# A graph layer on one core: first output layer of two chunks during the drain of the edge loop, gathers written out, x plus bias on VectorE, first bias amid the node features

## The diff under test

Gathers are written out for all groups, take their indices from `src_sb` directly, and wait only for a free message buffer. x is loaded ahead of the attribute loads of the loop, and VectorE adds the bias to one tile of it per round of four steps. m1 of the first two groups follows unit 8 of the node features; later units use two PSUM banks, so that u2[0] is opened and its bias laid before the remaining units. The layer-one product of output chunks 0 and 1 is issued between the last sums, in u2; layer two takes u1. The last four window starts are read inside the last four steps, and the last match is made in the last one. One copy and one compare on VectorE become tensor-tensor operations. Not shown: a check that widens the span test when late groups touch the nodes of the two early chunks (otherwise the slow path runs), and the exchange of u1 and u2 in the output functions.

```diff
-    H1_BEFORE_M1 = UNITS - 5
+    LATE = (NG - 1) // 32 * 32
+    H1_BEFORE_M1 = 8
...
+        def h1_bank(u):
+
+            return 4 + u % 4 if u < H1_BEFORE_M1 else 6 + u % 2
...
+            sp.dma_start(z[:, :, :], x.rearrange("(t p) f -> p t f", p=P)).then_inc(x_loaded, 16)
...
-            BLOCK = UNROLL * TILES
-
-            def copy_indices(n, c):
-
-                pool.tensor_copy(idx_now[:, c, :], src_sb[:, bass.ds(n * BLOCK, BLOCK)]).then_inc(idx_ready, 1)
-
-            def gather(g, k, n, last=False):
-
-                if k % UNROLL == 0:
-                    pool.wait_ge(idx_ready, n + 1)
-                if k % UNROLL == 2 and not last:
-                    for i in range(UNROLL):
-                        if positive(n):
-                            pool.wait_ge(gathered[i], n * (16 * TILES))
-                    copy_indices(n + 1, 1 - k // UNROLL)
-                read = g - 3 if isinstance(g, int) else nc.snap(g - 3)
-                pool.wait_ge(h1_stored, 16 * UNITS)
-                if positive(read):
-                    pool.wait_ge(msg_read, read)
+            pool.wait_ge(h1_stored, 16 * UNITS)
+            for g in range(NG):
+                if g >= 4:
+                    pool.wait_ge(msg_read, g - 3)
                 for j in range(TILES):
-                    i = k % UNROLL * TILES + j
-                    pool.indirect_dma_start(msg[:, k % UNROLL, j * F:(j + 1) * F], None, h1_table,
-                                            bass.IndirectOffsetOnAxis(idx_now[:, k // UNROLL, i:i + 1], 0))\
-                        .then_inc(gathered[k % UNROLL], 16)
-
-            turn = 2 * UNROLL
-            assert NG % turn == 0
-            copy_indices(0, 0)
-            for k in range(turn):
-                gather(k, k, k // UNROLL)
-            with pool.Fori(1, NG // turn - 1) as q:
-                for k in range(turn):
-                    gather(q * turn + k, k, q * 2 + k // UNROLL)
-            for k in range(turn):
-                gather(NG - turn + k, k, NG // UNROLL - 2 + k // UNROLL, last=(k >= UNROLL))
-
-            pool.wait_ge(x_loaded, 16)
-            pool.wait_ge(bias_loaded, 64)
-            for t in range(NTILES):
-                last = pool.tensor_tensor(z[:, t, :], z[:, t, :], o2_bias[:, :], ALU.add)
-            last.then_inc(xb_ready, 1)
...
+                if edge and s == 0:
+                    act.wait_ge(banks_open, 2)
+                if not edge or s + 1 < NG:
                     lay_bias(s + 1, k + 1)
...
-            lay_bias(1, 1)
...
+            def open_banks(b):
+
+                for h in range(2):
+                    last = nc.tensor.matmul(u2[b][:, h, :], zeros_bf[:, 0:P], zeros_bf[:, :], start=True, stop=False,
+                                            skip_group_check=True)
+                last.then_inc(banks_open, 1)
...
+            def o1(c):
+                n = chunk_tiles(c) * P
+                if c >= 2:
+                    pe.wait_ge(t_ready, c - 1)
+                for h in range(KF):
+                    for kf in range(KF):
+                        last = nc.tensor.matmul(u2[c % 2][:, h, 0:n], o1_sb[:, kf, h * P:(h + 1) * P],
+                                                agg[:, kf, first_tile(c) * P:first_tile(c) * P + n],
+                                                start=(kf == 0), stop=(kf == KF - 1))
+                last.then_inc(o1_done, 1)
+
+            def early_o1(c):
+
+                if c == 0:
+                    pe.wait_ge(o_loaded, 32)
+                    pe.wait_ge(agg_added, LATE)
+                pe.wait_ge(wf_ready, NG - 1 + 2 * c)
+                o1(c)
...
-                if tail and g == NG - 1:
-                    pe.wait_ge(wf_ready, NG - 1)
-                    for _ in range(12):
-                        nc.tensor.matmul(u2[NG % 2][:, 0, :], zeros_bf[:, 0:P], zeros_bf[:, :], start=True, stop=True,
-                                         skip_group_check=True)
                 pe.wait_ge(msg_ready, messages)
...
+                if edge and s == 0:
+                    pe.wait_ge(h1_ready, UNITS)
+                    open_banks(1)
                 if not edge or s + 2 < NG:
                     m1(s + 2, (k + 2) % UNROLL, q + (k + 2) // UNROLL, fits)
+                if fits and edge and s > NG:
+                    early_o1(s - NG - 1)
...
+            pe.wait_ge(h1_ready, H1_BEFORE_M1 - 2)
+            open_banks(0)
...
+            def outputs(early):
+                if not early:
+                    pe.wait_ge(o_loaded, 32)
+                    pe.wait_ge(agg_added, NG)
+                    o1(0)
+                    o1(1)
                 for c in range(CHUNKS):
-                    if c + 1 < CHUNKS:
+                    if c == 0:
+                        pe.wait_ge(agg_added, NG - 1)
+                    if c == 1:
+                        pe.wait_ge(agg_added, NG)
+                    if 2 <= c + 1 < CHUNKS:
                         o1(c + 1)
                     o2(c)
...
-                nc.vector.tensor_scalar(place[:, k, :], iota[:, :], tile_off[:, bass.ds(g, 1)], None,
+                nc.vector.tensor_tensor(place[:, k, :], iota[:, :], tile_off[:, bass.ds(g, 1)].to_broadcast([P, WIN]),
...
-                nc.vector.tensor_copy(tiles_sb[:, b, :], tile_sum[(k + 1) % 2]).then_inc(tiles_copied, 1)
+                nc.vector.tensor_tensor(tiles_sb[:, b, :], tile_sum[(k + 1) % 2], zero[:, 0:1].to_broadcast([P, F]),
+                                        ALU.add).then_inc(tiles_copied, 1)
...
+            def residual(t):
+
+                dve.wait_ge(x_loaded, 16)
+                nc.vector.tensor_tensor(z[:, bass.ds(t, 1), :], z[:, bass.ds(t, 1), :], o2_bias[:, :].unsqueeze(1),
+                                        ALU.add).then_inc(xb_ready, 1)
...
+                tail = fits and edge and s >= NG - UNROLL
+                ahead = [dve.value_load(base_i[0:1, s:s + 1], min_val=0, max_val=N)] if tail else []
                 if mid:
                     message(s - 1, (k - 1) % UNROLL, q + (k - 1) // UNROLL)
+                if fits and edge and s == NG - 1:
+                    match_own(s, k)
+                    place_own(s, k)
+                    weigh_own(s, k)
...
+                return ahead
...
-                starts = [window_start(n) for n in range(g - 3, g + 1)]
-                if fits:
-                    match_own(g, k)
-                    place_own(g, k)
-                    weigh_own(g, k)
...
+                        else:
+                            o_clamp(0)
+                            o_act(0)
...
+                    residual(q - 1)
+                residual(NTILES - 1)
+                starts = []
                 for s in range(NG - UNROLL, NG):
-                    step(s, s % UNROLL, fits, s // UNROLL)
-                last_messages(fits)
+                    starts += step(s, s % UNROLL, fits, s // UNROLL)
```

More of the change, by code:

```diff
@@ L69, in gnn_resnorm_kernel @@
     UNITS = (NTILES + 1) // 2
-    H1_BEFORE_M1 = UNITS - 5
+    LATE = (NG - 1) // 32 * 32
+    H1_BEFORE_M1 = 8
     CHUNKS = (NTILES + TILES - 1) // TILES
-    assert KF == 2 and NG % UNROLL == 0 and N + WIN <= NP + WIN and NWIN * WIN == NP
+    assert KF == 2 and NG % UNROLL == 0 and NG // UNROLL - 1 == NTILES and N + WIN <= NP + WIN and NWIN * WIN == NP
     with ExitStack() as ctx:
@@ L119, in gnn_resnorm_kernel @@
         group_span = sb("group_span", [NG, 2])
+        early_node = sb("early_node", [NG, 1])
         ends_wide = sb("ends_wide", [NG, TILES + 2, P])
@@ L137, in gnn_resnorm_kernel @@
         msg = sb("msg", [P, 4, TILES * F])
-        idx_now = sb("idx_now", [P, 2, UNROLL * TILES], I32)
         sel = sb("sel", [P, 2, TILES, WIN])
@@ L153, in gnn_resnorm_kernel @@
         half_one = sb("half_one", [P, 1])
+        zero = sb("zero", [P, 1])
         dst_loaded = sem("dst_loaded")
@@ L192, in gnn_resnorm_kernel @@
         wf_ready = sem("wf_ready")
-        idx_ready = sem("idx_ready")
         gathered = [sem(f"gathered{i}") for i in range(4)]
@@ L233, in chunk_tiles @@
             return (rest + 1) // 2 if c == 0 else rest // 2 if c == CHUNKS - 1 else TILES
+        EARLY = P * first_tile(2)
+        def h1_bank(u):
+            return 4 + u % 4 if u < H1_BEFORE_M1 else 6 + u % 2
         def count(g, half):
@@ L288, in _ @@
             sp.dma_start(o2_sb[:, :, :], o2_W.rearrange("(k p) f -> p k f", p=P)).then_inc(o_loaded, 16)
-            sp.dma_start(z[:, :, :], x.rearrange("(t p) f -> p t f", p=P)).then_inc(x_loaded, 16)
             with sp.Fori(4, NG // UNROLL) as q:
@@ L356, in _ @@
-            pool.wait_ge(bias_loaded, 64)
-            for t in range(NTILES):
-                last = pool.tensor_tensor(z[:, t, :], z[:, t, :], o2_bias[:, :], ALU.add)
-            last.then_inc(xb_ready, 1)
+            pool.wait_ge(h1_stored, 16 * UNITS)
+            for g in range(NG):
+                if g >= 4:
+                    pool.wait_ge(msg_read, g - 3)
```

(100 more changed lines are left out.)

## The program it belongs to

```python
h1 = h @ aw_W + aw_b
C = 0.5 * (jnp.cos(edge_weight * (PI / CUTOFF)) + 1.0)
Wf = ssp(ssp(edge_attr @ m1_W + m1_b) @ m2_W + m2_b)
Wf = Wf * C[:, None]
msg = h1[src] * Wf
agg = jax.ops.segment_sum(msg, dst, num_segments=n_nodes)
out = ssp(agg @ o1_W + o1_b) @ o2_W + o2_b
return _layernorm(h + out)
```

## The kernel as it stood

| what | before |
|---|---|
| median of 3 runs | 662.42 us (662.32 to 663.09) |
| the profiled execution | 662.57 us, its span 660.6 us |
| TensorE busy | 630.4 us (95%) |
| ScalarE busy | 561.1 us (85%) |
| VectorE busy | 547.6 us (83%) |
| GpSimd busy | 455.2 us (69%) |
| gathers, 416 | 424.3 us, 1020 ns of one, 115.9 us of idle before them by issue |
| VectorE copy of 128x256 after a group's sum, 104 | 44.1 us, 424 ns of one, 28.2 us idle before them, 27.9 of it by TensorE's sum |
| ScalarE in 200 to 300 us of the span | 95.27 us busy |
| granted TensorE clock, 590 to 600 / 600 to 605 / 605 to 610 us | 0.78 / 0.50 / 0.92 |

### Profiler output for the unedited kernel

How to read it: one execution, slowest core, us unless ns; L and a number is a source line. 1 busy time by engine, 2 the same in 40 slices (tenths; PEclk the granted TensorE clock), 3 DMA queues, 4 the chain that set the end, 5 groups by cost and what they waited for, 6 DMA issues and landing times. The chain is left out here.

```text
span 660.6 us, 25789 instructions
## 1 busy us (share of the span) xinstructions
PE 630.4 (95%) x10266; PEld 385.2 (58%) x10268; DVE 547.6 (83%) x991; ACT 561.1 (85%) x587; POOL 455.2 (69%) x476
## 2 busy tenths in 40 slices
PE   6989999999999999999999999999999999987992
PEld 5856655556555555555555555555555555553671
DVE  3548897998888888888888888888888888874785
ACT  3169998999999999999999999999999999961564
POOL 3057777777777777777777777777777777789000
PEclk9999999999999999999999999999999999996997
DMA  8644468343434344443434344343434444330022
GB/s 260 243 117 125 136 194 277 112 133 115 131 113 133 114 131 129 115 131 114 132 113 133 115 129 130 114 133 113 133 112 134 114 129 130 101 93 1 25 84 90
DMA packets 40765, 83.91 MB, mean 127 GB/s; under 512 B 8228, under 2 KB 19647, under 8 KB 40743
## 3 DMA queue, kind: packets, MB, share of 16 engines
q0 software_dynamic: 19968, 54.55, 27.7%
q1 hardware_dynamic: 20775, 29.07, 14.3%
HBM read 77.11 MB, written 6.48 MB: 127 GB/s over the span
## 5 line engine op out<-in xcount | busy, mean ns | idle before, releaser
L340 POOL DMA_INDIRECT msg<-h_table,idx_now x416 | 424.3, 1020 | 153.1 <-issue 115.9
L539 PE MATMUL psum<-m_sb,a 128*32 128x256 f32 x6656 | 378.3, 379 | 1.2 <-ACT psum L395 1.2
L539 PEld LDWEIGHTS psum<-m_sb,a 128*32 128x32 f32 x6656 | 210.8, 110 | 125.3 <-issue 2.0
L787 DVE SCALAR_TENSOR_TENSOR e<-e,psum 128x1024 f32<-128x1024 f32 (+1 forms) x105 | 127.1, 1211 | 31.6 <-ACT e L402 31.6
L395 ACT ACTIVATE psum<-m_bias 128x1024 f32<-128x1024 f32 x104 | 106.8, 1028 | 36.4 <-DVE e L787 27.3
L764 DVE SCALAR_TENSOR_TENSOR a<-e,psum 128x1024 f32<-128x1024 f32 x104 | 126.2, 1213 | 5.3 <-ACT e L382 5.3
L795 DVE TENSOR_TENSOR msg<-e,msg 128x1024 f32<-128x1024 f32 (+1 forms) x105 | 127.5, 1215 | 3.5 <-DMA msg<-h_table,idx_now 3.1
L402 ACT ACTIVATE e<-e,half_one 128x1024 f32<-128x1024 f32 (+1 forms) x105 | 119.0, 1134 | 0.0
L382 ACT ACTIVATE e<-e,half_one 128x1024 f32<-128x1024 f32 x104 | 118.7, 1142 | 0.1
L524 PE MATMUL psum<-att,m_sb 64*128 64x256 f32 x832 | 117.7, 402 | 0.0
L377 ACT ACTIVATE e<-psum 128x1024 f32<-128x1024 f32 x104 | 106.4, 1023 | 11.6 <-PE psum L524 11.5
(11 more groups left out here) (72 smaller groups left out, 258.9 us busy)
## 6 DMA issues: line engine op xcount, KB each, us to landing
att<-in_attrT SPq DMA_DIRECT2D x52, 256.0 KB, 2.8
msg<-h_table,idx_now POOLq DMA_INDIRECT x416
z<-in_x SPq DMA_DIRECT2D x1, 3200.0 KB
h_table<-h_sb SPq DMA_DIRECT2D x12, 256.0 KB, 2.7
out<-z SPq DMA_DIRECT2D x5, 512.0 KB
xT_sb<-in_xT SPq DMA_DIRECT2D x1, 1152.0 KB, 10.4
xT_sb<-in_xT SPq DMA_DIRECT2D x2, 512.0 KB, 6.4
xT_sb<-in_xT SPq DMA_DIRECT2D x1, 1024.0 KB, 8.0
```

The lines of the kernel that those rows point to most:

```text
L340: pool.indirect_dma_start(msg[:, k % UNROLL, j * F:(j + 1) * F], None, h1_table, bass.IndirectOffsetOnAxis(idx_now[:, k // UNROLL, i:i + 1 ...
L539: last = nc.tensor.matmul(u2[b][c:c + TWIN, h, j * F:(j + 1) * F], a1[:, b, e0 + c:e0 + c + TWIN], m2_sb[:, kf, :], start=False, stop=(kf ...
L787: nc.vector.scalar_tensor_tensor(out=e, in0=e, scalar=LN_MAX, in1=u2_part(b, half), op0=ALU.min, op1=ALU.max).then_inc(wf_ready, 1)
```

## Timing with the edit

Faster: a run takes 1.2% less time than it did.

The kernel after takes 654.92 us (652.24 to 656.30, 4 runs) against 662.37 us before (661.77 to 663.09, 4 runs): ratio 0.9882, 95% interval 0.9849 to 0.9915. The profiled execution took 655.02 us, its span 653.2 us.

What follows compares the result with a forecast made beforehand. The prediction took the loop as bound by the ScalarE to VectorE round and counted only its ends: 662.4 - 10.4 (output) - 1 (start) + 1 (additions) = 652.0 us, range 646.5 to 657.5.

Steps and rivals of the forecast that it cites:

- the output layer: Output: layer one of chunk 0 fills TensorE's wait for the last message, so layer two starts near 599.6, about 10.4 us earlier.
- the last message: Tail: window reads spread over four steps, the match ahead and gathers without index copies bring it about 3.5 us earlier.
- the cost of the additions in the loop: Loop: 25 x plus bias additions of about 0.42 us fall into VectorE's 0.27 us idles, costing about 1 us in all.
- what binds the loop: Loop: bound by the ScalarE to VectorE round, which the change leaves alone, so only the loop's ends were counted.
- the start, a gain of 1 us: Start: first m2 some 3 us sooner, but the load of x lies ahead of the attributes, so 1 us counted.
- its way to slower: Additions not absorbed (10.5 us), x delays attributes and gathers 5 us, tail gives only 5 us: about 673 us; slower 0.04.

## Review

### Why the forecast of 652.0 us held, and which of its steps did not

The kernel went from 662.37 to 654.92 us, within the forecast range of 646.5 to 657.5. The direction and the place, the stretch between the loop and the output, were right; the steps were not all right, and that the sum came so near is in part luck, as its terms missed in both directions.

- **Main cause.** The stretch from the message of group 102 to the first layer two of the output fell from 21.45 to 11.67 us. The largest part is the early first layer of chunks 0 and 1: undone alone, it cost 3.42 us (658.34 us; 4.28 us of that stretch). The x plus bias additions, moved from GpSimd to VectorE in the kernel before with x loaded early, gave 2.58 us (662.10 to 659.52 us, the latter 0.9943 to 0.9979 of the kernel before; 3.39 us of the stretch). The early reads and match, put back, cost 0.94 us (655.86 us; 1.19 us of the stretch), which the intervals don't separate from nothing. The three come to 8.86 of the 9.78 us of the stretch, and in time to 6.94 of the 7.45 us; they were measured in different kernels, and what the rest is stays open. A part of the gain runs through TensorE's clock: in the kernel before, layer one of chunk 0 took 5.47 us at a granted clock of 0.50; with the first layer put back behind the last window sum and the rest of the change kept, it took 2.83 us at 1.00.
- **Right in its place, near in its size: the output layer.** It was forecast that layer one in TensorE's wait would let layer two start about 10.4 us earlier. The stretch shrank by 9.78 us. That the two are so near is in part luck: the last message came less early than forecast (next point), from TensorE's sum of it to layer two it took 4.78 us where the forecast's own times leave 5.8 (from 3.5 us before 597.33 to 599.6), and the 3.39 us of the additions were not in its reasons. Seen from the start of the span layer two started 7.39 us earlier, because the loop ended 2.39 us later.
- **Wrong in its reason: the last message, about 3.5 us earlier by early reads and by gathers without index copies.** From the message of group 102 to the first half of the last message it took 5.98 us before and 4.75 after, 1.23 less; to TensorE's sum of it 8.77 and 6.89, 1.88 less. The gathers did not get faster: a gather and the idle time by issue before it took 1.299 us before and 1.332 after ((424.3 + 115.9) / 416 and (427.5 + 126.4) / 416), and the last one landed so late that this half waited 1.63 us for it.
- **Missed: what the additions did on GpSimd.** The forecast counted them only as a cost on VectorE, 1 us. It had the row that showed their harm, an own_sel of 0.80 us in the drain, where the same operation takes 0.28 us elsewhere, and did not ask why. With the additions off GpSimd it took 0.29 us there. The Trainium skill's page "SBUF — State Buffer", section "SBUF: two separate sides", says that a VectorE operation with two SBUF inputs and a GpSimd operation that reads SBUF exclude each other on a shared pair of ports. The traces agree in part: own_sel and message, with two inputs in SBUF, were slowed, and the filter, with one in PSUM, was not (0.67 us beside the additions, 0.68 without). But the clamp, with one input in SBUF, was slowed too (0.93 against 0.55 us), and a second own_sel operation, with two, took its usual 0.28 us beside the additions in the kernel before and 0.86 in that with x loaded early. That the additions slow VectorE is shown by moving them; through which ports was not tried.
- **Wrong: the cost of the additions in the loop.** It was put at 1 us in all. From the message of group 20 to that of group 101 it took 430.12 us before (154.27 to 584.39) and 430.11 after (157.32 to 587.43): nothing.
- **Wrong in its premise: what binds the loop.** The forecast took ScalarE and VectorE for it. From 200 to 300 us of the span TensorE was busy for 100.00 us before and after, ScalarE for 95.27 and 95.28. As the step of the loop did not change, this cost the forecast nothing.
- **Wrong in sign: the start, a gain of 1 us.** The first m2 did come 3.15 us sooner, as forecast (3 us). But the loop ended 2.39 us later; in the two kernels with the same start and only the drain changed it ended 1.64 and 0.53 later. The load of x, put in front of the attributes, filled the DMA engines (350 GB/s); the first message waited 3.70 us for its gather, an m1 3.65 us for its attributes, and after three microseconds without a matmul TensorE ran at a granted clock of 0.50 (1.2 in place of 2.4 GHz), an m2 taking 5.33 in place of 3.66 us. The forecast had this only as its way to slower. It also took the old place of the load as free, which it was not: a message waited 2.42 us there, and the load moved early by itself changed nothing (662.10 us, ratio 0.9989, 0.9965 to 1.0014).
- **Not seen: the drain would have taken most of an early start back anyway.** With x loaded tile by tile the loop reached the message of group 102 4.15 us sooner than in the kernel after, yet the kernel took 653.85 us, only 1.07 less, with overlapping intervals. The last message waited 3.16 us for its gather and came 2.84 us sooner, and 1.70 of these were lost when layer one of chunk 1 ran at a lowered clock (5.40 in place of 3.70 us). The gathers now end the chain: they are 65% of the chain that ended last in the kernel after, where TensorE is 89% of it in the kernel with only the additions and the load of x moved, and from the first gather's start to the last one's end it takes 550.7 to 554.0 us in all eight kernels.

So the middle of the forecast, 2.9 us low, is missed mainly at the start of the loop: a gain of 1 us was put where 2.39 us were lost in the profiled execution. The additions, 1 us cheaper than forecast, and the stretch, 0.62 us less shortened, make up the rest.

### What to carry to other kernels

Before work is put on an idle engine beside a critical stretch, compare the same operation inside and outside that stretch: one that is twice as long there may be paying for the neighbour, and moving the work away shows it. A large load is not hidden by being early; look for what else has to land in those microseconds, and reckon that a wait of TensorE can be paid twice, the second time by its clock, as the m2 of 5.33 in place of 3.66 us was here. And an earlier start of a loop is worth only what its slowest supply, here the gathers, can follow to the end.

### What was not expected of the hardware

- GpSimd's additions of 128x256 took 714 ns in the median and stretched VectorE operations on SBUF by a factor of up to 2.9 in the kernel before (0.80 against 0.28 us), though the two engines wrote different tiles.
- The step of the loop did not come from ScalarE and VectorE alone, as forecast. Messages followed each other at 5.19 to 5.23 us in the first steps before, and at 5.31 in steady state in both kernels; m2 started at 567.70, 573.01 and 578.32 after, with m1 and the sums between them and no gap. That TensorE sets the 5.31 us is read from these rows and from its 100.00 us busy in 100, and was not tried.
- In the same steady state one gather in four took 1.15 us and the next 1.05 in place of 0.95, so that GpSimd also came to 5.31 us per group, before and after. What ties them is open.
